# Moving products, a short convolution and sums between engines in a selective scan

## What was changed

Ten of the 24 pairs of units have their product du * B made by GpSimd: DMA spreads the rows of B into a ring of five SBUF buffers, GpSimd multiplies two units at a time in place, and VectorE scans from there; TensorE's spread and VectorE's product fall away for these 20 units. The additions on GpSimd (L816) go, products with C are written over the rows of C, and all 48 are summed by TensorE. The four taps are multiplied into the projection (x_taps), so that TensorE accumulates four shifted projections, and VectorE's tap operations go. The bias of softplus becomes a row of the matmul, and its last sum moves from GpSimd to VectorE. The units at which front operations stand are redone. The weights of the convolution stage, and the banded taps, are loaded at the kernel's start.

```diff
-SILU = 26
+SILU = 25
+SILU_UNITS = 3
 EARLY = 4
 LATE = 2
 QUAD = 4
-SUM_QUADS = 3
 QUADS = UNITS // QUAD
 QUADS_T = STATES // QUAD
-C_RING = 3
+C_RING = 4
 B_RING = 4
 
-FRONT_AT = {17: ("split", 0), 19: ("delta", 0), 20: ("delta", 1), 21: ("du", 0), 22: ("delta", 2)}
-
-REST_AT = {1: ("du", 1), 8: ("du", 2)}
+POOL_PAIRS = (3, 5, 7, 9, 11, 13, 17, 19, 21, 23)
+SLOTS = 5
+IN_AHEAD = 2
+B_AHEAD = 6
+
+FRONT_AT = {16: ("split", 0), 19: ("du", 0), 22: ("du", 1)}
+
+REST_AT = {4: ("du", 2)}
 LAG = 12
+
+
+def by_pool(u):
+    return u // 2 in POOL_PAIRS
+
+
+def on_vector(u):
+
+    return sum(not by_pool(v) for v in range(u))
...
+        a["dt_w"][:, 2 * RANK, img] = w["dt_b"][:, 0:P]
+        a["dt_w"][:, 2 * RANK, 2, lo:hi] = w["dt_b"][:, P:INNER]
...
+    taps = np.ascontiguousarray(w["conv_w"].transpose(0, 2, 1)).reshape(LAYERS, TAPS * INNER)
+    return {"mamba_front": joined(FRONT_COLS), "mamba_taps": taps, "mamba_scan": np.ascontiguousarray(joined(SCAN_COLS).transpose(1, 0, 2))}
...
-        xs = sb("m_xs", [P, TILES, N + TAPS])
-        cv = sb("m_cv", [P, TILES, N])
-        ex = cv
+        hh = sb("m_hh", [CH, 2, N + TAPS - 1])
+        x_taps = sb("m_x_taps", [CH, TAPS, INNER])
+        zr = sb("m_zr", [P, TILES, N])
+        ex = zr
         mid = sb("m_mid", [STATE_ROWS, N], bf16)
         res = sb("m_res", [STATE_ROWS, N])
-        c_out = sb("m_c_out", [STATE_ROWS, N])
-        dts = sb("m_dts", [2 * RANK, N])
+        bc_out = sb("m_bc_out", [2 * STATE_ROWS, N])
+        dts = sb("m_dts", [2 * RANK + 1, N])
...
-        hc = sb("m_hc", [P, SUM_QUADS * QUAD, N])
+        inflow_sb = sb("m_inflow", [P, SLOTS, 2, N])
...
+            def spread(it, kind, t, states, to, done, between=None):
+
+                for lo, hi, img in (((0, P, t),) if t < 2 else ((REST, P, 1), (0, REST, 0))):
+                    if hi == REST and between is not None:
+                        bc_is_stored(between)
+                    src = bc_rows[bass.ds(it, 1), kind, img, states, :].rearrange("o s n -> o (s n)")
+                    sp.dma_start(to[lo:hi, :, :].rearrange("p s n -> p (s n)"),
+                                 src.broadcast_to([hi - lo, (states.stop - states.start) * N])).then_inc(done, 16)
+
+            def load_c(it, q, between=None):
...
+            def load_b(it, q, fresh):
+
+                for pair in (2 * q, 2 * q + 1):
+                    if pair in POOL_PAIRS:
+                        i = POOL_PAIRS.index(pair)
+                        t, s = divmod(2 * pair, STATES)
+                        if not fresh:
+                            before = POOL_PAIRS[i - SLOTS] if i >= SLOTS else POOL_PAIRS[i + SLOTS] - UNITS // 2
+                            sp.wait_ge(h_ready, BEGUN + AHEAD + UNITS * it + 2 * (before + 1))
+                        spread(it, 0, t, slice(s, s + 2), inflow_sb[:, i % SLOTS, :, :], b_in[i % SLOTS])
...
+                    ahead = q + C_RING - 1
+                    if ahead < QUADS or not last:
+                        sp.wait_ge(summed, BEGUN + AHEAD + QUADS * it + q)
+                        if ahead < QUADS:
+                            load_c(it, ahead, it + 1 if q == 7 and not last else None)
+                        else:
+                            load_c(it + 1, ahead - QUADS)
+                    group = q + B_AHEAD
+                    if group < QUADS:
+                        load_b(it, group, False)
                     elif not last:
-                        sp.wait_ge(multiplied, BEGUN + AHEAD + UNITS * it + QUAD * (q + 1))
-                        load_c(it + 1, q + C_RING - QUADS, True)
+                        load_b(it + 1, group - QUADS, False)
...
+            load_taps(0)
             load_xa(1, 0, 0, 1)
-            store_c(0)
-            c_is_stored(0)
-            for q in range(C_RING):
-                load_c(0, q, True)
+            conv_weights.load(sp, conv_weights_in)
+            sp.wait_ge(line_ready, BEGUN + 1)
+            sp.dma_start(band_dram, tap_line.rearrange("c d k -> c (d k)")).then_inc(line_stored, 16)
+            store_bc(0)
+            bc_is_stored(0)
+            for q in range(C_RING - 1):
+                load_c(0, q)
+            for q in range(B_AHEAD):
+                load_b(0, q, True)
...
+            def project_z(a, t, done):
+
+                if t == 0:
+                    pe.wait_ge(normed, BEGUN + a + 1)
+                if t < 2:
+                    mm(front[:, t, :], in_w[:, INNER:INNER + P], hh[:, t, TAPS - 1:TAPS - 1 + N],
+                       start=True, stop=True).then_inc(z_ready, 1)
                 else:
-                    j = part - 2
-                    last = mm(front[j * REST:(j + 1) * REST, 2, :], in_w[:, c0 + P:c0 + INNER], xm[:, j, :],
-                              start=True, stop=True)
-                last.then_inc(done, 1)
-
-            def project_x(a, part, done, fresh):
-                if part == 0:
-                    if fresh is not None:
-                        pe.wait_ge(front_w_in, BEGUN + 16 * (fresh + 1))
-                    pe.wait_ge(normed, BEGUN + a + 1)
-                if part == 2:
                     pe.wait_ge(out_added, BEGUN + 2 * done)
-                inner(0, part, xs_ready)
-
-            def project_z(a, part):
-                if part % 2 == 0:
-                    pe.wait_ge(xs_copied, BEGUN + 2 * a + 1 + part // 2)
-                inner(INNER, part, z_ready)
+                    for j in range(2):
+                        last = mm(front[j * REST:(j + 1) * REST, 2, :], in_w[:, INNER + P:2 * INNER],
+                                  hh[:, j, TAPS - 1:TAPS - 1 + N], start=True, stop=True)
+                    last.then_inc(z_ready, 1)
+
+            def project_x(a, t, k, fresh):
+
+                if t == 0 and k == 0 and fresh is not None:
+                    pe.wait_ge(taps_ready, BEGUN + fresh + 1)
+                if k == 0 and t != 1:
+                    pe.wait_ge(z_copied, BEGUN + 2 * a + 1 + t // 2)
+                if t < 2:
+                    last = mm(front[:, t, :], x_taps[:, k, 0:P], hh[:, t, k:k + N], start=(k == 0), stop=(k == TAPS - 1))
+                else:
+                    for j in range(2):
+                        last = mm(front[j * REST:(j + 1) * REST, 2, :], x_taps[:, k, P:INNER], hh[:, j, k:k + N],
+                                  start=(k == 0), stop=(k == TAPS - 1))
+                if k == TAPS - 1:
+                    last.then_inc(x_ready, 1)
...
+            X_AT = ((11, 12, 13, 13), (16, 19, 19, 21), (23, 24, 27, 27))
...
-                places = {2: (2, 3), QUAD: (2, 2, 3, 3)} if s == 0 else {2: (0, 2), QUAD: (0, 1, 2, 3)}
-                for slot, place in enumerate(places[slots]):
+                places = (2, 2, 3, 3) if s == 0 else (0, 1, 2, 3)
+                for slot, place in enumerate(places):
                     if place == i:
-                        if slot == 0:
-                            pe.wait_ge(quad_ready, BEGUN + QUADS * it + q + 1)
-                        last = mm(y_ps[:], ident[:], hc[:, QUAD * (q % SUM_QUADS) + slot, :],
-                                  start=False, stop=(s == QUADS_T - 1 and slot == slots - 1))
-                        if slot == slots - 1:
+                        if slot % 2 == 0:
+                            pe.wait_ge(multiplied, BEGUN + AHEAD + UNITS * it + QUAD * q + slot + 2)
+                        last = mm(y_ps[:], ident[:], c_sb[:, QUAD * (q % C_RING) + slot, :],
+                                  start=False, stop=(s == QUADS_T - 1 and slot == QUAD - 1))
+                        if slot == QUAD - 1:
...
+                        if not by_pool(u + LATE): broadcast_b(it, par, u + LATE)
...
+            def halo(a, par):
+
+                act.wait_ge(keep_set, BEGUN + a)
+                act.wait_ge(x_ready, BEGUN + TILES * a)
+                fn(hh[:, :, 0:TAPS - 1], hh[:, :, N:N + TAPS - 1], ACT.Copy,
+                   scale=keep_now[0:CH, 1 - par:2 - par]).then_inc(halo_saved, 1)
+
             def affine(a, fresh):
                 if fresh is not None:
                     act.wait_ge(front_w_in, BEGUN + 16 * (fresh + 1))
                 act.wait_ge(scaled, BEGUN + a + 1)
-                fn(xm[:], xm[:], ACT.Identity, scale=ln_g[:], bias=ln_b[:]).then_inc(normed, 1)
-
-            def copy_xs(a, half):
+                act.wait_ge(halo_saved, BEGUN + a + 1)
+                fn(hh[:, :, TAPS - 1:TAPS - 1 + N], xm[:], ACT.Identity, scale=ln_g[:], bias=ln_b[:]).then_inc(normed, 1)
...
-            def first_tap(a, t):
-                act.wait_ge(xs_copied, BEGUN + 2 * a + 1 + t // 2)
-                fn(cv[:, t, :], xs[:, t, 0:N], ACT.Identity, scale=conv_w[:, t, 0:1],
-                   bias=conv_b[:, t:t + 1]).then_inc(tap0_done, 1)
...
             def conv_silu(a, par):
-                act.wait_ge(tap_done, BEGUN + TAP_OPS * (a + 1))
-                fn(xc[par][:], cv[:], ACT.Silu).then_inc(xc_ready, 1)
+                for t in range(TILES):
```

(183 more changed lines are left out.)

261 lines of the change are left out of this document (107 added, 154 removed).

## What the kernel has to compute

```python
h = layernorm(seq) * ln_g + ln_b
xs, z = split(h @ in_w)                                   # 2 x 192 channels
xc = silu(sum(conv_w[:, k] * xp[:, k:k + L, :] for k in range(4)) + conv_b)   # xp: xs padded by 3 in front
dt, Bm, Cm = split(xc @ xproj_w)                          # 6, 16, 16
delta = softplus(dt @ dt_w + dt_b)
dA = exp(delta[..., None] * -exp(A_log))
dBx = delta[..., None] * Bm[:, :, None, :] * xc[..., None]
hstates[l] = dA[l] * hstates[l - 1] + dBx[l]              # along the 4096 tokens, for 16 states
y = (einsum('blds,bls->bld', hstates, Cm) + Dp * xc) * silu(z)
seq = seq + y @ out_w
```

## Baseline

| what | figure |
|---|---|
| median of three runs | 4701.9 us |
| profiled execution | 4699.87 us, span 4698.1 us |
| span: TensorE, VectorE, ScalarE, GpSimd busy | 3653.1, 3744.1, 2502.1, 2421.1 us |
| 500 to 1000 us: TensorE, VectorE, ScalarE, GpSimd busy | 394.79, 492.94, 280.16, 359.79 us |
| 500 to 1000 us: granted TensorE clock, DMA share | 0.94, 0.46 |
| sums of softplus on GpSimd (L786), 96 in all | 1270 ns each |
| 3330 to 3520 us: TensorE (L1043) waiting for the pooled sums of VectorE | 18.1 us |

### One profiled run, no edit

One profiled execution on the slowest core, in us unless ns is written; L12 is line 12 of the kernel. 1 busy time (PEld: TensorE's weight loads), 2 busy tenths in 40 slices (PEclk: granted clock), 3 DMA queues, 4 the chain that ended last, 5 costly groups with the idle time before them and its releaser, 6 DMA issues. The chain is left out here.

```text
span 4698.1 us, 44595 instructions
## 1 busy us (share of the span) xinstructions
PE 3653.1 (78%) x9845; PEld 1404.4 (30%) x9845; DVE 3744.1 (80%) x4489; ACT 2502.1 (53%) x3727; POOL 2421.1 (52%) x1157
## 2 busy tenths in 40 slices
PE   4778787877777777788788787877449997888887
PEld 1222222222222222222222222222126343334333
DVE  4999999999999999999999999999450122554454
ACT  4555555555555555555555555555130684555555
POOL 2667777677777667777766767777300000110011
PEclk8999999999999999998998999999769897888888
DMA  2444444445444444444444444444566221000010
GB/s 93 132 131 140 136 136 139 136 127 143 137 136 139 140 127 133 140 135 136 140 136 127 140 138 138 137 136 133 138 146 134 78 84 29 7 20 27 0 27 14
DMA packets 196125, 524.41 MB, mean 112 GB/s; under 512 B 112486, under 2 KB 113576, under 8 KB 144136
## 3 DMA queue, kind: packets, MB, share of 16 engines
q1 hardware_dynamic: 190480, 520.56, 38.5%
q10 hardware_dynamic: 5400, 1.54, 0.2%
HBM read 481.85 MB, written 40.19 MB: 111 GB/s over the span
## 5 line engine op out<-in xcount | busy, mean ns | idle before, releaser
L811 POOL TENSOR_TENSOR m_hc<-m_hs,m_c_sb 128x1024 f32<-128x1024 f32 x768 | 1844.8, 2414 | 887.6 <-PE m_y_ps L435 742.1
L741 DVE TENSOR_TENSOR_SCAN m_hs<-m_da,m_carry,m_b_ps 128x512 f32<-128x512 f32 x1536 | 1941.2, 1265 | 0.0
L435 PE MATMUL m_y_ps<-m_hc,m_ident 128*128 128x512 f32 x2688 | 1490.3, 638 | 0.0
L609 ACT ACTIVATE m_da<-m_delta,m_scan_w 128x512 f32<-128x512 f32 x1536 | 1041.8, 713 | 332.0 <-DVE m_hs L741 290.0
L445 PE MATMUL m_b_ps<-m_b_parts,m_sel 96*128 96x512 bf16 x1536 | 630.0, 410 | 674.6 <-DVE m_hs L741 665.2
L732 DVE TENSOR_TENSOR m_b_ps<-m_du,m_b_ps 128x512 f32<-128x512 f32 x1536 | 1030.3, 673 | 17.8 <-POOL m_du L790 14.4
L1719 POOL CAST t_h<-t_a 128x1024 fp8e5<-128x1024 f16 x64 | 73.0, 1140 | 1249.0 <-DVE t_a L1684 1249.0
L445 PEld LDWEIGHTS m_b_ps<-m_b_parts,m_sel 96*128 96x128 bf16 x1536 | 151.4, 99 | 1670.1 <-DVE m_hs L741 1507.3
L435 PEld LDWEIGHTS m_y_ps<-m_hc,m_ident 128*128 128x128 f32 x2688 | 551.1, 208 | 294.1 <-issue 253.2
L672 DVE SCALAR_TENSOR_TENSOR m_cv<-m_xs,m_front_w,m_cv 128x512 f32<-128x512 f32 x288 | 324.5, 1128 | 10.6 <-ACT m_cv L518 9.5
L514 ACT ACTIVATE m_xs<-m_front 128x1024 f32<-128x1024 f32 x64 | 51.9, 811 | 378.9 <-PE m_front L367 335.1
(11 more groups left out here) (167 smaller groups left out, 4347.8 us busy)
## 6 DMA issues: line engine op xcount, KB each, us to landing
m_c_sb<-c_rows SPq DMA_DIRECT2D x256, 1024.0 KB, 4.7
m_c_sb<-c_rows SPq DMA_DIRECT2D x256, 512.0 KB, 6.4
seq<-m_xr SPq DMA_DIRECT2D x32, 384.0 KB, 6.6
c_band<-band_dram SPq DMA_DIRECT2D x96, 112.0 KB, 3.2
m_xa<-in_x SPq DMA_DIRECT2D x16, 384.0 KB, 5.6
m_xr<-in_x SPq DMA_DIRECT2D x16, 384.0 KB, 4.2
m_xa<-seq SPq DMA_DIRECT2D x16, 384.0 KB, 5.8
m_xr<-seq SPq DMA_DIRECT2D x16, 384.0 KB, 3.9
```

The source lines that it names most:

```text
L435: last = mm(y_ps[:], ident[:], hc[:, QUAD * (q % SUM_QUADS) + slot, :], start=False, stop=(s == QUADS_T - 1 and slot == slots - 1))
L609: fn(da[:, u % RING, :], delta[par][:, t, :], ACT.Exp, scale=a_neg[:, layer, u:u + 1]).then_inc(da_ready, 1)
L741: nc.vector.tensor_tensor_scan(hs[:, u % RING, :], da[:, u % RING, :], b_ps[:, u % B_RING, :], carry[:, u:u + 1], ALU.mult, ALU.add).then_ ...
L811: last = nc.gpsimd.tensor_tensor(hc[:, slot + i:slot + i + 2, :], hs[:, u % RING:u % RING + 2, :], c_sb[:, slot + i:slot + i + 2, :], ALU. ...
```

## Expected

TensorE with GpSimd were to bound the scan step at about 95 us instead of about 102. 4702 - 214 (scan) - 30 (convolution) + 5 (start) gave 4463 us; predicted 4460, range 4330 to 4580.

## On the chip

Slower: a run takes 1.3% more time than it did.

The kernel became slower: 4764.02 us, the median of four runs (4755.44 to 4770.16), against 4701.66 us before; ratio 1.013, 95% interval 1.0113 to 1.0148. The profiled execution has a span of 4761.1 us against 4698.1.

A forecast was written before the change was run, and what follows sets the result against it.

The forecast's parts named there:

- it would need about 80 us: VectorE per scan step: about 100 us, less products (13.4) and tap operations (9.9), plus three softplus sums (at most 1.1 each).
- the way to the other side: Scan stage: scans and products both reading SBUF may hold each other up; GpSimd product 3.1 us, step 110, kernel about 4930.
- The bound by TensorE and GpSimd, 95 us,: Scan stage: TensorE with GpSimd should bound a step at about 95 us, saving 6.7 us x 32 = 214 us.
- the sums had said 92 and 87: Work per scan step: TensorE about 92 us (80 - 8 + 6.6 + 13), GpSimd about 87 us.
- TensorE's term: TensorE per scan step: 80 us, less 8 for broadcasts, plus 6.6 for sums and 13 for projections, about 92 us.
- twelve more: TensorE per scan step: twelve more projections, two passes of about 0.55 us busy time each, 13 us.
- the six more sums: TensorE per scan step: six more sums, two passes of about 0.55 us busy time each, 6.6 us.
- The convolution stage: Start of the convolution: early weights remove TensorE's 63.8 us wait, the x loads remain; 30 us less expected.
- The start: Kernel's start: loads there, which VectorE now waits for, cost perhaps 5 us.

## Review

### Why the prediction was wrong

The forecast was 4460 us; the kernel took 4764, against 4702 before. It reasoned that VectorE, which bounds the scan stage, would need only 80 us a step, and that TensorE with GpSimd would then hold the step at 95 us instead of 102.

**The main cause.** In the kernel after, 20 of the 48 scans of a step read both of their streams, decay and inflow, from SBUF, while GpSimd multiplies out of SBUF at the same time. Such a scan, when it begins while GpSimd is at an instruction, ends only 1.08 us after that instruction has ended; in the trace 627 of 640 did. On average it takes 2340 ns, where one with its inflow in PSUM takes 1261. That is 20 x 1.08 = 21.6 us a step, and it eats what VectorE had been spared: 20 products of 671 ns and nine tap operations of 1100 ns are 23.3 us, and three sums of softplus of 663 ns give back 2.0. VectorE came out at 102.2 us of work a step, where it had 100.7 before. (The terms add up to 101.0; VectorE's records overlap by some 0.08 us each, so that such sums are good to a microsecond or two.) With nothing changed but the decays of these units moved to PSUM, so that each scan reads one stream from SBUF, all scans took 1265 ns and the kernel 4304 us, 0.917 of the kernel before and 460 us less than with the decays in SBUF. With GpSimd's products cut to one column and the scans left as they were, the scans took 1312 ns and the kernel 4306 us, in a single run. So it takes both: two streams in SBUF, and GpSimd at work. With this the scan stage became 111 us longer, and the start and the later stages gave back 48.

**The step that failed** is "it would need about 80 us", the sum for VectorE. It took the duration of a scan to be the same wherever its inputs lie. With the decays in PSUM VectorE does work 448.06 / 5.5 = 81.5 us a step; the number was nearly right, for a kernel that was not the one built.

**The warning was in the rows.** The prediction did name, as the way to the other side, that VectorE's tap operations with both operands in SBUF took 750 ns before GpSimd was in full work and 1100 beside it. It then put the price on GpSimd's product (3.1 us), none on the scan, and left a chance of 4 in 100 for a slower kernel. Measured, the scan carried most of it (+1.08 us each, 21.6 us a step), GpSimd's products less (2.36 us undisturbed, 2.67 and 2.92 beside such scans, about 13 us a step). Putting the ratio of the tap operations, 1100 / 750, on a scan of 1.26 us would have given 1.85 us, 12 us a step more for VectorE: 92 us, still below the 95 us assumed for the step, and little over half of what was measured. The ratio misleads because 1100 ns is a mean of two kinds. In the whole trace of the kernel before, 163 of the 288 tap operations began while GpSimd was idle and took 733 ns on average; the other 125 all ended 0.55 us after the GpSimd instruction beside which they began, and took 1643 ns on average. So the ratio tells how often GpSimd was met at work, not what meeting it costs; in the kernel after it was met by 629 of 640 scans.

**The bound by TensorE and GpSimd, 95 us,** was not what held the kernel after, and was also too high. With the clash removed by the decays in PSUM the step took 90.9 us, with TensorE busy 82.3 and GpSimd 84.0 us of it; the sums had said 92 and 87. What holds that step, in which no engine is always busy, was not separated. TensorE's term was too high because the prediction took 0.55 us of busy time for every recorded pass of a projection. Two of the four rows of projections, 1000 to 1500 us, decays in PSUM:

```profile
L432 PE MATMUL m_front<-m_hh,m_x_taps 96*128 96x512 f32 x96 | 45.2, 592 | 0.0
L435 PE MATMUL m_front<-m_hh,m_x_taps 96*64 96x512 f32 x88 | 22.6, 612 | 0.0
```

Their passes come to 0.47 and 0.26 us of busy time; the mean of one is 0.6 us, so the records of the second kind overlap more than half. All four rows together (12.8 and 6.5 us for the other two) are 15.8 us a step, where the two rows of projections before were 8.7: twelve more cost 7 us and not 13, and the six more sums 3.3 us and not 6.6. Without the clash the forecast would thus have missed on the other side, by 156 us, with 4304 us below its range as well.

**The convolution stage** gave 38 us between the end of the scan stage and its gate, where 30 were expected: TensorE no longer waits 63.8 us for the last small weight, and VectorE takes its sums as x arrives. **The start** was expected 5 us longer for the loads put there, and the first scan came 5 us earlier; no run shows why.

**What the rest is worth.** With the whole change except the units on GpSimd the kernel took 4447 us, 249 us less than before, a step of 95.2 us bound by VectorE at 93.4. Giving GpSimd 20 units with both streams in SBUF turned that gain into a loss of 62 us; giving them with one stream in SBUF added 143 us to it.

The Trainium skill states the rule, in the page "SBUF — State Buffer", section "Who interferes with whom": a VectorE instruction with two SBUF inputs contends with a GpSimd instruction that reads SBUF, and one with at most one SBUF input, outside the performance modes that use two ports, does not. The traces agree on both halves: 2340 ns with two, 1265 ns with one beside the same products; and the sum of softplus, which reads one operand from PSUM, took 663 ns in the kernel after, beside a busy GpSimd, and 670 ns with GpSimd's products cut to one column.

### What to carry to other kernels

Before work is moved from VectorE to GpSimd, list for each VectorE instruction that stays how many of its tensor inputs will lie in SBUF: here one input more in SBUF raised the price of 20 scans by 86% and cost 460 us, and a PSUM buffer that the move itself had freed took the other input at no price that was seen (ScalarE's write there took 686 ns, to SBUF 708). When two rows of one instruction differ (750 and 1100 ns here), look at single records and at what the slow ones run beside: a mean can mix two kinds, and their shares change with the neighbour. For a scan that always meets a GpSimd product of 2.36 us at a random point, half of the product and the 1.08 us behind it give an estimate of 2.26 us; 2.34 were measured. Judge a change of several parts by its parts: here one part hid a gain of 249 us.

### What was not expected of the hardware

A scan with both streams in SBUF does not run at a lower pace beside GpSimd: it waits for the end of GpSimd's instruction. Three such scans of VectorE, kernel after:

```profile
1004.44 1.91 DVE L799 TENSOR_TENSOR_SCAN m_hs<-m_da,m_carry,m_inflow 128x512 f32<-128x512 f32 x1
...
1013.02 2.08 DVE L799 TENSOR_TENSOR_SCAN m_hs<-m_da,m_carry,m_inflow 128x512 f32<-128x512 f32 x1
...
1015.61 2.72 DVE L799 TENSOR_TENSOR_SCAN m_hs<-m_da,m_carry,m_inflow 128x512 f32<-128x512 f32 x1
```

and GpSimd there:

```profile
1004.00 1.27 POOL L853 TENSOR_TENSOR m_du<-m_delta,m_xc 128x512 f32<-128x512 f32 x1 [1.46 <-DVE m_delta L731]
1005.22 8.80 POOL L896 TENSOR_TENSOR m_c_sb<-m_hs,m_c_sb 128x1024 f32<-128x1024 f32 x3
1013.98 3.27 POOL L865 TENSOR_TENSOR m_inflow<-m_du,m_inflow 128x1024 f32<-128x1024 f32 x1
1017.22 2.18 POOL L853 TENSOR_TENSOR m_du<-m_delta,m_xc 128x512 f32<-128x512 f32 x1
```

The scans end at 1006.35, 1015.10 and 1018.33, and the GpSimd instructions beside which they began end at 1005.27, 1014.02 and 1017.25: 1.08 us earlier each time. Over the whole trace, 629 of the 640 scans with both streams in SBUF began while GpSimd was at an instruction; 627 of them ended 1.076 to 1.086 us after it, whatever was left of it when they began. The 11 that found GpSimd idle took 1.25 to 1.28 us.

GpSimd waits in its turn. The product at 1013.98 begins when the scan at 1013.02 has its turn, and takes 3.27 us instead of 2.36; the product for du at 1017.22 takes 2.18 us, where the one at 1004.00, which no scan held up, took 1.27. Of the 320 products with B, the 187 that began while such a scan was waiting took 3.26 us on average, the other 133 took 2.37. So each side gives way to about one whole instruction of the other, by turns. The 1.08 us are some 0.2 us less than a scan alone, and the 0.91 us that a product loses are again 0.2 us less; this much of an instruction seems to run beside the other's (an estimate from these rows).

The page "SBUF — State Buffer" of the Trainium skill, section "SBUF: two separate sides", says that whichever of the two starts first has the shared ports for its whole instruction, and that the other is blocked fully. The trace agrees: a scan that took its share of a common bandwidth would not end at a fixed 1.08 us after GpSimd's instruction.
